# Reordering the attention iterations of a two-layer attention and mixture-of-experts kernel

### What is the reference?

```python
# x, ctx: 8 batches x 256 tokens x 256 features; 16 heads of 16
x = x + L0_xattn(layernorm(x), ctx, ctx, mask)        # softmax(q k^T) v, then Wo, with biases
x = x + L0_ffn(layernorm(x))                          # 8 experts, top 2, gate/up/down with SiLU
x = x + L1_xattn(layernorm(x), ctx, mask_BxS2)        # the same form of attention
x = x + L1_ffn(layernorm(x))

def L0_xattn(queries, keys, values, mask):
    q, k, v = heads(queries @ Wq.T + bq), heads(keys @ Wk.T + bk), heads(values @ Wv.T + bv)
    energy = where(mask == 0, -1e20, einsum('nqhd,nkhd->nhqk', q, k))
    attn = softmax(energy / sqrt(256), axis=3)
    return einsum('nhqk,nkhd->nqhd', attn, v).reshape(N, Q, E) @ Wo.T + bo

def L1_ffn(x):                                        # 8 experts of 1024, top 1, capacity 320
    t = x.reshape(-1, D)
    probs = softmax(t @ Wr); idx = argmax(probs); pmax = max(probs)
    pos = position of the token among those of its expert
    kept = pos < cap
    comb = where(kept, relu(rows @ W1) @ W2 of the token, t)
    return comb * where(kept, pmax, 1)
```

### What was edited?

- TensorE: the transpose of the maxima moves from unit 6 to unit 7, behind its scores; the routing's transpose moves from unit 5 to 6, its logits to behind the last unit and its ranks to behind the output projection. The wait for the previous batch's routing now stands ahead of the second maximum, and is for the read of the bank instead of the whole chain.
- VectorE: the sum of layer 0's expert rows (`combine`) moves from behind the maxima's split into the third group of reductions. The residual comes before the slots of the routing. The passing on of overflowing rows and the copy of the values out of PSUM leave VectorE.
- ScalarE: it copies the values out of PSUM, without a bias. The bias of the values goes through the output projection once in each prologue, and is added to the output bias. In layer 1 it also scales overflowing rows, which GpSimd then adds.
- GpSimd: the copy of the context for the values' projection is gone (TensorE reads the context itself). In layer 1 one chain of operations computes the inverse roots of both norms; before there were two. The fetch of the expert rows moves to the end of the iteration before.

The diff, cut to its core:

```diff
-R0_RSTD = ROOT_STEPS + 2
-R0_HOT, R0_SLOT, R0_LINKS = 6, 9, 11
+R0_RSTD, R1_RSTD = ROOT_STEPS + 2, 3
+R0_HOT, R0_READ, R0_SLOT, R0_LINKS = 6, 7, 9, 11
...
-R1_HOT, R1_SLOT, R1_LINKS = 5, 10, 12
+R1_HOT, R1_READ, R1_OVER, R1_SLOT, R1_LINKS = 5, 6, 9, 10, 12
...
+            roots = [0]
+
+            def roots1(at):
+
+                chain, start = s["root1"], roots[0]
+                of0, of = slice((at - 1) * QC, at * QC), slice((at + 3) * QC, (at + 4) * QC)
+                parts = ([(mv0[:, of0, 1], rstd0[:, of0], "r0_rstd")] if at > 0 else []) + ([(mean_var[:, of, 1], rstd[:, of], "rstd_ready")] if at + 3 < B else [])
+                n = len(parts)
+                var, y, t = root0[:, 0, 0:n * QC], root0[:, 1, 0:n * QC], root0[:, 2, 0:n * QC]
+                if at > 0:
+                    pool.wait_ge(s["r0_ln"], (B + at) * QC)
+                if at + 3 < B:
+                    pool.wait_ge(s["ln"], (T + (at + 4) * QC) * 2)
+                for i, (mv, _, _) in enumerate(parts):
+                    pool.tensor_scalar(var[:, i * QC:(i + 1) * QC], mv, EPS, None, ALU.add).then_inc(chain, 1)
+                start += n
+                pool.wait_ge(chain, start)
+                pool.tensor_scalar(y.bitcast(I32), var.bitcast(I32), -0.5, float(0x5F3759DF), ALU.mult, ALU.add).then_inc(chain, 1)
+                for k in range(ROOT_NEWTON):
+                    pool.wait_ge(chain, start + 1 + 4 * k)
+                    pool.tensor_tensor(t, y, y, ALU.mult).then_inc(chain, 1)
+                    pool.wait_ge(chain, start + 2 + 4 * k)
+                    pool.tensor_tensor(t, t, var, ALU.mult).then_inc(chain, 1)
+                    pool.wait_ge(chain, start + 3 + 4 * k)
+                    pool.tensor_scalar(t, t, -0.5, 1.5, ALU.mult, ALU.add).then_inc(chain, 1)
+                    pool.wait_ge(chain, start + 4 + 4 * k)
+                    if k < ROOT_NEWTON - 1:
+                        pool.tensor_tensor(y, y, t, ALU.mult).then_inc(chain, 1)
+                for i, (_, to, done) in enumerate(parts):
+                    pool.tensor_tensor(to, y[:, i * QC:(i + 1) * QC], t[:, i * QC:(i + 1) * QC], ALU.mult).then_inc(s[done], 1)
+                roots[0] = start + 4 * ROOT_NEWTON
+                if at > 0:
+                    done = B * R0_RSTD + (at - 1) * R1_RSTD
+                    pool.wait_ge(s["r0_rstd"], done + 1)
+                    pool.tensor_tensor(shift0[:, 0, of0], mv0[:, of0, 0], rstd0[:, of0], ALU.mult).then_inc(s["r0_rstd"], 1)
+                    pool.wait_ge(s["r0_rstd"], done + 2)
+                    pool.tensor_scalar(shift0[:, 1, of0], shift0[:, 0, of0], -1.0, None, ALU.mult).then_inc(s["r0_rstd"], 1)
...
-            def copy_ctx(b, at):
-                wait(pool, "v_psum", b.n)
-                pool.tensor_copy(ctxv[:, :, :], ctxT[:, :, bass.ds(at * S, S)]).then_inc(s["ctxv_ready"], 1)
-
             def add_bias(b, at, layer):
 
                 pool.wait_ge(s["xn_ready"], b.n + 1)
+                pool.wait_ge(s["bo_ready"], layer + 1)
                 xv = xs[:, bass.ds(at * QC, QC), :]
...
+            def pass_rows(r):
+
+                pool.wait_ge(s["over_scaled"], r + 1)
+                xv = xs[:, r * QC:(r + 1) * QC, :]
+                pool.tensor_tensor(xv, xv, over_rows, ALU.add).then_inc(s["passed"], 1)
 
             def iteration(layer, b, at, more, prep):
-                if layer == 1 and at + 3 < B:
-                    fetch_rows(at + 3)
                 if prep:
-                    pool.wait_ge(s["rstd_ready"], (2 if layer == 0 else at + 5) * ROOT_STEPS)
+                    pool.wait_ge(s["rstd_ready"], 2 * ROOT_STEPS if layer == 0 else 5 * ROOT_STEPS + at)
                     norm_apply(b.plus(2), at + 2)
-                if at > 0:
-                    list_std(layer * B + at - 1)
+                if layer == 0 and at > 0:
+                    list_std(at - 1)
                 if prep:
                     k_rest(b.plus(2))
-                if more:
-                    copy_ctx(b.plus(1), at + 1)
+                if layer == 1:
+                    roots1(at)
                 if prep:
                     q_rest(b.plus(2))
                 add_bias(b, at, layer)
                     list_rows(at - 2)
                 if layer == 1 and at > 1:
                     place_rows(at - 2)
-                if layer == 1 and at + 3 < B:
-                    inv_std1(at + 3)
+                    pass_rows(at - 2)
+                if layer == 1 and at + 4 < B:
+                    fetch_rows(at + 4)
 
...
+            def v_evac(b):
+                act.wait_ge(s["v_psum"], b.n + 1)
+                act.activation(v[:, b.p, :, :, 0:HD], misc[:, :].rearrange("p (t h d) -> p t h d", t=QC, h=H), ACT.Copy).then_inc(s["v_ready"], 1)
...
+            def over_scale(r):
+
+                act.wait_ge(s["r1_vec"], r * R1_LINKS + R1_OVER)
+                wait(act, "passed", r)
+                for t in range(QC):
+                    ins = act.activation(over_rows[:, t, :], list_row[:, r % 2, t, 0:D], ACT.Copy, scale=pos[:, 1, r * QC + t:r * QC + t + 1])
+                ins.then_inc(s["over_scaled"], 1)
 
...
                     xnT_evac(b2)
-                if listing:
-                    list_norm(layer * B + at - 1)
+                if listing and layer == 0:
+                    list_norm(at - 1)
                 exp(b, 2, layer)
                 if prep:
                     k_mid(b2)
                     q_evac(b2, layer)
                     q_high(b2)
                 exp(b, 3, layer)
+                if listing and layer == 1:
+                    list_norm(B + at - 1)
                 exp(b, 4, layer)
                 if prep:
                     q_mid(b2)
-                for u in range(5, UNITS):
-                    if more and u == UNITS - 1:
-                        write_max(b.plus(1))
-                    exp(b, u, layer)
-                    if listing and u == 5:
-                        list_evac(layer * B + at - 1)
+                exp(b, 5, layer)
+                exp(b, 6, layer)
+                if listing:
+                    list_evac(layer * B + at - 1)
+                exp(b, 7, layer)
+                if more:
+                    write_max(b.plus(1))
+                if layer == 1 and at > 1:
+                    over_scale(at - 2)
                 if more:
                     load_max(b.plus(1))
+                    v_evac(b.plus(1))
...
-            def v_proj(b, layer):
-                pe.wait_ge(s["ctxv_ready"], b.n + 1)
+            def v_proj(b, at, layer):
                 pe.wait_ge(s["mT_ready"], b.n + 1)
                 for t in range(QC):
                     for c in range(C):
-                        ins = pe.matmul(misc[:, t * D:(t + 1) * D], ctxv[:, c, t * P:(t + 1) * P], wv[layer][:, c, :],
+                        ins = pe.matmul(misc[:, t * D:(t + 1) * D], ctxT[:, c, at * S + t * P:at * S + (t + 1) * P], wv[layer][:, c, :],
                                         start=(c == 0), stop=(c == C - 1), skip_group_check=True)
...
+                for g in range(G // 2):
+                    ins = pe.matmul(ps[5][:, 0:D], bv[layer][:, g:g + 1].broadcast_to([P, P]), wo[layer][:, g, :], start=(g == 0), stop=(g == G // 2 - 1))
+                ins.then_inc(s["bo_psum"], 1)
...
+                if r > 0:
+                    pe.wait_ge(*routed(n - 1, R0_READ, R1_READ))
...
-                if at > 1:
-                    pe.wait_ge(*routed(layer * B + at - 2, R0_LINKS, R1_LINKS))
                 for u in range(UNITS):
                     first = more and u < G
                     if prep and u == 0:
                         max_unit(b1, u, 0, layer)
                     scores(b, u, 1, layer)
                     if first:
+                        if u == 0 and at == 0:
+                            pe.wait_ge(s["bo_ready"], layer + 1)
+                        if u == 0 and at > 1:
+                            pe.wait_ge(*routed(layer * B + at - 2, R0_READ, R1_READ))
                         max_unit(b1, u, 1, layer)
+                    if more and u == UNITS - 1:
+                        if prep:
+                            pe.wait_ge(s["qf_ready"], b2.n * 2 + 2)
+                        else:
+                            pe.wait_ge(s["v_ready"], b.n + 1)
+                        max_transpose(b1)
                     if u > 0:
                         values(b, u - 1)
                     if first:
                         q_proj(b2, layer)
                     if first:
                         max_unit(b1, u, 3, layer)
-                    if more and u == 6:
-                        if prep:
-                            pe.wait_ge(s["qf_ready"], b2.n * 2 + 2)
-                        else:
-                            pe.wait_ge(s["v_ready"], b.n + 1)
-                        max_transpose(b1)
-                    if listing and u == 5:
+                    if listing and u == 6:
```

(94 more changed lines are left out.)

3 lines of the change are left out of this document (removed).

### Where does the old version spend its time?

One profiled execution on the slowest core, in us unless ns is written; L12 is line 12 of the kernel. 1 busy time (PEld: TensorE's weight loads), 2 busy tenths in 40 slices (PEclk: granted clock), 3 DMA queues, 4 the chain that ended last, 5 costly groups with the idle time before them and its releaser, 6 DMA issues. The chain is left out here.

```text
span 946.2 us, 14269 instructions
## 1 busy us (share of the span) xinstructions
PE 740.9 (78%) x4643; PEld 487.4 (52%) x4643; DVE 544.2 (58%) x1374; ACT 327.9 (35%) x674; POOL 390.9 (41%) x705
## 2 busy tenths in 40 slices
PE   1558889989898629999925678888888753999995
PEld 1324555555554315666613335544554422999995
DVE  1346677777775352333331687888888642655642
ACT  0204335424433312222202055335544341655642
POOL 7712555565464260000066436666654131223232
PEclk9788999989998858999965589888988975999998
DMA  7591854683589022222223622353244213466540
GB/s 255 131 206 40 237 173 142 212 253 93 194 267 338 24 73 67 81 89 89 68 61 95 152 75 81 96 148 107 77 108 120 91 44 102 117 186 162 153 125 6
DMA packets 107978, 121.54 MB, mean 128 GB/s; under 512 B 13660, under 2 KB 94428, under 8 KB 107858
## 3 DMA queue, kind: packets, MB, share of 16 engines
q1 hardware_dynamic: 97810, 106.19, 38.1%
q0 software_dynamic: 6784, 12.33, 5.3%
q10 hardware_dynamic: 3312, 2.11, 0.8%
HBM read 71.87 MB, written 49.45 MB: 128 GB/s over the span
## 5 line engine op out<-in xcount | busy, mean ns | idle before, releaser
L791 ACT ACTIVATE prob<-ps 128x512 f32<-128x512 f32 x256 | 138.3, 595 | 262.2 <-PE ps L1008 160.8
L1290 DVE TENSOR_REDUCE mx<-ps 128x2 f32<-128x512 f32 x256 | 166.2, 686 | 68.7 <-PE ps L981 47.2
L978 PE MATMUL ps<-qk 97*128 97x256 bf16 x512 | 107.3, 295 | 32.2 <-DVE mx L1290 20.8
L1005 PE MATMUL ps<-qk 100*128 100x256 bf16 x512 | 98.8, 289 | 13.6 <-DMA qk<-m_parts 9.5
L1022 PE MATMUL ps<-prob,v 128*32 128x256 f32 x1024 | 90.0, 431 | 22.2 <-ACT prob L791 11.1
L978 PEld LDWEIGHTS ps<-qk 97*128 97x128 bf16 x512 | 39.4, 101 | 101.1 <-DVE mx L1290 70.1
L589 POOL DMA_INDIRECT xn_all<-y_tiles,y_slot x32 | 31.3, 979 | 134.1 <-DMA y_tiles<-prob 125.2
L1170 PE MATMUL ps<-w_place,prob 128*128 x156 | 77.2, 619 | 1.5 <-ACT prob L869 1.5
L727 POOL DMA_INDIRECT out<-eo,y_slot x24 | 36.4, 1518 | 98.1 <-ACT eo L911 89.1
L1005 PEld LDWEIGHTS ps<-qk 100*128 100x128 bf16 x512 | 49.9, 104 | 45.8 <-issue 16.4
L1247 PE MATMUL ps<-w,hT_high 128*128 128x256 f32 (+1 forms) x384 | 70.5, 283 | 0.0
(11 more groups left out here) (176 smaller groups left out, 1396.0 us busy)
## 6 DMA issues: line engine op xcount, KB each, us to landing
x_lists<-gate SPq DMA_DIRECT2D x16, 1024.0 KB, 9.3
w_raw<-in_w SPq DMA_DIRECT2D x16, 1024.0 KB, 6.0
k_parts<-ks SPq DMA_DIRECT2D x16, 384.0 KB, 2.7
q_parts<-qs SPq DMA_DIRECT2D x16, 384.0 KB, 2.7
qk<-q_parts SPq DMA_DIRECT2D x32, 192.0 KB
qk<-k_parts SPq DMA_DIRECT2D x32, 192.0 KB
prob<-x_lists SPq DMA_DIRECT2D x39, 128.0 KB, 2.0
y_tiles<-prob SPq DMA_DIRECT2D x39, 128.0 KB, 1.8
```

The lines of the kernel that those rows point to most:

```text
L791: ins = act.activation(prob[:, u % 4, 2 * half:2 * half + 2, :], ps[2 * (u % 2) + half][:, :].rearrange("p (h s) -> p h s", h=2), ACT.Exp, ...
L978: ins = pe.matmul(bank[:, j * S:(j + 1) * S], qk[0:ROW_MASK + 1, b.p, 0, h, c * P:(c + 1) * P], qk[0:ROW_MASK + 1, b.p, 1, h, :], start=(j ...
L1005: ins = pe.matmul(bank[:, j * S:(j + 1) * S], qk[0:ROWS, b.p, 1, h, c * P:(c + 1) * P], qk[0:ROWS, b.p, 0, h, :], start=(j == 0), stop=(la ...
L1290: dve.tensor_reduce(mx[:, c, 2 * pair:2 * pair + 2], mps[k % 2][:, :].rearrange("p (h s) -> p h s", h=2), AX_X, ALU.max).then_inc(s["mx_do ...
```

### How fast was the old version?

| | before |
|---|---|
| median of 3 runs | 951.57 us (941.66 to 960.22) |
| the profiled execution: time, span | 947.9 us, 946.2 us |
| TensorE busy | 740.9 us (78%) |
| VectorE busy | 544.2 us (58%) |
| GpSimd busy | 390.9 us (41%) |
| ScalarE busy | 327.9 us (35%) |
| DMA | 121.54 MB, mean 128 GB/s |
| granted TensorE clock, mean | 0.88 |

### Faster or slower?

Run time went up by 0.65%.

| | before | after |
|---|---|---|
| median of 18 runs | 948.15 us (941.43 to 964.82) | 952.86 us (948.15 to 959.09) |
| ratio to before | | 1.0065, 95% interval 1.0037 to 1.0093 |
| profiled span | 946.2 us | 953.1 us |

The kernel became slightly slower. Each ratio here sets a kernel against executions of the kernel before taken beside it, without those that took over 1.5% more than the fastest of their kernel, so it is not the quotient of the medians shown (1.0050 in this table).

The account below looks back on a forecast made before the run. It took the first attention stage as bound by TensorE, the second by VectorE and TensorE handing to each other. Sum: 951.6 - 19 (first stage) - 9 (second) + 3 (prologues, tail), about 927 us, range 909 to 948.

Parts of the forecast that it names:

- layer 1's attention: Second attention stage: transpose's wait and VectorE work go, expert rows cost some back; 1.3 us an iteration net, 9 us won.
- layer 0's attention: First attention stage: TensorE's waits go and VectorE gives back time; 2.5, perhaps 3 us an iteration, about 19 us over seven.
- the strongest way to a slower kernel: Second attention stage: one root chain delays ScalarE ahead of the fifth exponential; 4 us in six iterations, 24 us; about 972 us.
- The expert rows' place in the max pass: Second attention stage: expert rows (1.78 us, statistics behind them) delay the max pass's last reductions, partly where VectorE waits anyway.
- the wait on the positions' count: First attention stage: next key projection waits 2.04 us for list positions to be counted; this wait was to go.
- the one ahead of the transpose: First attention stage: transpose of the maxima holds TensorE 0.84 us ahead of the last scores; to be covered by the exponential.
- better packed work: First attention stage: better packed TensorE perhaps raises the gain from 2.5 to 3 us an iteration.
- Prologues and tail: Outside the attention iterations: the prologues' bias products and the tail's new waits take back some 3 us.

### Why was the prediction wrong?

The prediction expected a kernel about 2.5% faster (927 us, range 909 to 948); it took 952.9 us, 0.65% slower than before (interval 0.37 to 0.93%). The sum failed in two terms: layer 1's attention, where the cost of joining two root chains was left out, and layer 0's attention, where a gain was more than doubled.

**Main cause, shown.** In layer 1's attention the change joins two root chains of GpSimd (the short dependent operations that compute the inverse roots of a norm) into one. The chain computes the root for the list rows (the previous batch's rows, on their way to the routing), whose input has long been there, and the root for the expert rows' norm, whose input is made in the middle of the iteration, so the list rows now wait for both. The list of changes doesn't name it, but the diff also moves ScalarE's normalisation of the list rows from behind the second exponential to ahead of the fifth. There it waited 4.7 to 4.95 us in four iterations (24.0 us over the stage, against 7.0 before), and in each of the four the fifth exponential began 1.6 to 2.0 us after its scores were done. With only that normalisation moved behind the sixth exponential, the kernel took 940.4 us instead of 952.9 (ratio to before 0.994, interval 0.990 to 0.998, against 1.0065), and layer 1's seven intervals between residual additions 205.4 us instead of 218.0. With the two chains apart again, and the normalisation behind the second exponential, it took 941.1 us, and those intervals 206.8 us.

**Where the time shows.** TensorE's waits on the exponentials fell from 8.4 to 0.9 us in layer 1 when the normalisation was moved (before the change they were 7.1 us), and those on the maxima's load from 8.3 to 1.7 us, but others grew. What carries the difference is TensorE's own work: busy 179.1 us in the changed kernel and 169.2 with the move, on the same 1190 instructions, at mean granted clocks of 0.82 and 0.88 (before: 166.1 us at 0.88). In one iteration TensorE had idled 2.4 us for VectorE and went on at 1.2 GHz; fed by late exponentials it stayed there for about 10 us. In the same iteration with the normalisation moved it was idle nearly as long, and back at 2.4 GHz after about 7 us. The stretch lasted 10.2 us in each of the four iterations, and 6.8 us in each with the normalisation moved. The Trainium skill, "TensorE: Matmul & The Clock Gate", section "A second HAM failure mode: psum-queue depth-cycling", describes short idle times between groups of matmuls that let the clock swing between its two levels, and throughput lost by that. This trace agrees, with idle times of 2.39 us ahead of the slow stretch and 0.71 us in it.

**Step by step.**

- *The root chain was named as the strongest way to a slower kernel, and held improbable (0.09 for over 2% slower).* The step that failed is leaving it out of the sum, at nothing. The mechanism was right: ScalarE waits in its queue ahead of the fifth exponential. The trace of the kernel before spoke for it: the root stood 6.75 us after the addition of the expert rows began, and that addition was placed behind eleven of sixteen maxima. In the changed kernel the chain ended 8.5 us after that addition began. The price was 4 us in each of six iterations; it happened in four, where both roots are due, and these grew by 4.2, 3.9, 3.8 and 5.5 us. That the sizes fit is partly luck: with the normalisation moved, only 8.1 of these 17.4 us came back (15.3 with the chains apart), and another 4.0 us in the last interval, where it had waited 2.77 us.
- *Layer 1 was to win 9 us net; it lost 15.9.* VectorE did become 10.0 us less busy there (159.4 to 149.4), but with TensorE, VectorE and ScalarE handing to each other that isn't a gain by itself: with the normalisation moved VectorE was busy for 161.8 us on as many instructions (431 and 432), and the stage was 12.6 us shorter. The expert rows' place in the max pass (the stretch in which the next batch's maxima are made and reduced), the cost that the sum did hold, was not measurable on the kernel: done alone to the kernel before it gave a ratio of 1.0007 (0.9949 to 1.0065). TensorE's wait in the max pass rose by 9.2 us, while its waits for the reading of the values and ahead of the transposed maxima fell by 9.7 us; its idle time in all rose by 4.4 us. The prediction took the addition at 1.78 us, as before; in the max pass it took 2.65 us in the iteration looked at.
- *Layer 0 was to win 19 us; it won 7.1.* The waits were real, but they were read from one iteration and multiplied by seven. Over the seven iterations of the trace before, the wait on the positions' count was 4.2 us in two places, and the one ahead of the transpose 4.2 us in five, 8.4 us together, where the sum took 2.9 us for the two in each of seven iterations. TensorE's idle time in the stage fell by only 1.7 us; the other 5.4 us of the gain are its busy time (198.2 to 192.8 us on the same 1398 instructions, at mean clocks of 0.95 and 0.98), which the sum had only as better packed work, at up to 0.5 us an iteration. So the direction came out, but mostly not by the waits that it was put down to. A wait came that the sum didn't have either: TensorE idled 10.4 us in four places until the transposed maxima had come back from DRAM, as they set out later. With the maxima's path put back, layer 0's seven intervals took 209.4 us instead of 215.1, and the kernel 949.0 us instead of 952.9; but once the root chains were apart, putting the maxima's path back won nothing more (946.7 against 941.1 us). So the wait is a cost in the stage, and not shown as one of the kernel without ScalarE's.
- *Prologues and tail were to take 3 us.* The tail took 2.2 us more, the stretch between the two attention stages 3.1 us less and the start 0.9 us less. This was small either way.

**Left open.** With the normalisation moved, layer 1 still takes 3.2 us more than before: 9.3 us more in the first four intervals and 6.1 us less in the last three. With the chains apart the first four were only 2.1 us longer than before, and what of the shared chain holds the other 7 us isn't shown; in the third and fourth a further stretch at 1.2 GHz near the start of the interval (6.8 and 3.4 us) was there with the normalisation moved, as in the changed kernel (3.4 and 3.4 us). All this is read from one execution of each kernel. The expert rows in the max pass are a candidate (3.4 us in that stage's trace when done alone to the kernel before), but they weren't taken out of that kernel. Nor is it explained why the maxima's early path helps layer 1 with the shared chain (211.7 against 218.0 us) and doesn't with two chains (208.8 against 206.8).

### What carries over to other kernels?

Joining two short chains on an engine with room saves its time and costs the earlier of the two its start: ask who waits for the earlier result, and what stands behind that waiter in its own queue. An engine that is 36% busy can still stop the others, if one of its instructions waits ahead of work that is ready; moving the waiter two exponentials back won 12.6 us in its stage here, where work taken off VectorE had shown no gain. Before a wait of one iteration is multiplied, the list of waits over the whole stage tells how often it occurs.

### What did the runs show of the hardware?

A wait on ScalarE showed mostly as slower instructions on TensorE: 9.9 us more busy time on the same 1190 instructions over the stage. Before the change the four intervals of about 31 us ran at a mean granted clock of 0.89, after it at 0.76 to 0.81. Each of them had one stretch of about 6.8 us at 1.2 GHz before; the changed kernel's had one of 10.2 us and one of 3.4 or 6.8 us. With the normalisation moved they ran at 0.90, 0.89, 0.80 and 0.85. An interval of the changed kernel, and the one that answers to it with the normalisation moved:

```profile
596.12:631.06 34.94, 29.83 (x183) 17.10 (x184) 24.44 (x70) 15.26 (x30) 14.77 (x30) 0.76 0.27 71
```

```profile
591.78:622.70 30.92, 26.29 (x183) 14.88 (x184) 25.98 (x70) 15.15 (x30) 14.78 (x30) 0.89 0.32 81
```

The 4.0 us between them are 3.5 us of TensorE's busy time and 0.5 us of its idle time. It is the one of the four that gained most; the third was 34.65 us long in the changed kernel and still 34.45 us with the normalisation moved.

VectorE's time for the same instruction changed with its place. The 16 additions of expert rows in layer 1 took 0.47 us each in the mean behind the split of the maxima, and 0.66 us each in the max pass. One operation of that split (six in these intervals) took 1.04 us in the mean before, 0.19 us in the changed kernel and 0.86 us with the normalisation moved. No run here separates the cause.

The 24 KB write of the maxima to DRAM landed 1.4 us after its issue in the median before, and 3.4 us after the change, and in the iteration at 660 us the load behind it could be issued only 3.4 us after the write:

```profile
660.18 0.32 ACTq L786 DMA_DIRECT2D m_parts<-m_T  x1
...
663.55 0.24 ACTq L792 DMA_DIRECT2D qk<-m_parts  x1
```

At that time, in the changed kernel, the queries' and keys' parts are being loaded (six transfers issued from 659.73 us on, with the next ones from 663.24). The Trainium skill, "DMA: Bandwidth & Descriptors", section "Anatomy of one DMA — SWDGE (gpsimd) path", gives about 2.0 us of fixed cost to a transfer that goes out from GpSimd. This write goes out from ScalarE, so its median of 1.4 us before doesn't test that figure. That the other loads cause the longer landing fits the times, but no run here took them away.
